# Two head groups share the context bank, and the first loads move to ScalarE's queue

## What was changed

The values are stored in pairs of heads, [head of an even group, zeros, head of an odd group], 9 columns each. A PV step of an even group multiplies by [values, zeros], one of an odd group by [zeros, values], and both add into 18 rows of a strip. E and T then come once for two groups, and the division takes two groups; the weights of Wv and Wo are permuted on the host to fit. The first loads of weights, of the rotations and of the positions of layer 0 are issued by ScalarE. The constants of the list scheduler (urgencies, head starts, holds) are other ones, so the order of all steps is another.

```diff
+SLOT = HD0 + 1
+PAIRS = H0 // 2
...
         if c == 0:
-            step(("FIRST",), 0, [("DGE", 2.5)], [("IN", 0)])
-        step(("ROT", c), .1, [("DGE", .4)], [("IN", c)])
-        step(("POSR", 0, c), .2 + c, [("DGE", 1.1)], [("ROT", c)] + ([stack_asked[c - 1]] if c else []))
+            step(("FIRST",), 0, [("ACT", 1.5)])
+        step(("ROT", c), .1, [("ACT", .5)], [("IN", c)])
+        step(("POSR", 0, c), .2 + c, [("ACT", 2.0)], [("ROT", c)] + ([stack_asked[c - 1]] if c else []))
         step(("POSR", 1, c), 4, [("DGE", 1.1)], [("M2", 3 + c)])
-    step(("DENSE",), .3, [("DGE", .4)], [("SW", 1, 2)])
+    step(("DENSE",), .3, [("ACT", .5)], [("SW", 1, 2)])
     for i in range(2):
...
-            deps += [("E", u - 1)] if st == 0 and u else []
+            deps += [("E", u - 1)] if st == 0 and u and not g % 2 else []
...
-        step(("E", u), 0, [("ACT", .38)], [pvs[-1]] + ([("T", u - 2)] if u >= 2 else []))
-        step(("T", u), 1, [("PE", .22), ("DVE", .3)], [("E", u)], "bank")
+        if g % 2:
+            step(("E", u), 0, [("ACT", .38)], [pvs[-1]] + ([("T", u - 4)] if u >= 4 else []))
+            step(("T", u), 1, [("PE", .22), ("DVE", .5)], [("E", u)], "bank")
...
-        vst = sb("vst", [P, 2, NT, H0, HD0 + 1])
+        vst = sb("vst", [P, 2, NT, PAIRS, 3, SLOT])
...
-        rz = sb("rz", [P, ABUF, TPC, GH])
+        rz = sb("rz", [P, 4, TPC, GH, 2])
...
-                if kind == "FIRST":
-                    load_weights(0)
-                if kind == "DENSE":
-                    load_dense(0)
-                if kind == "ROT":
-                    c = step[1]
-                    load(rot[:, :, cols(c)], rot_d[:, :, cols(c)], f"rot_in{c}")
-                if kind == "POSR":
+                if kind == "POSR" and step[1]:
...
-            pool.memset(vst[:, :, :, :, HD0:HD0 + 1].rearrange("p u t h o -> p (u t h) o"), 1.0)\
-                .then_inc(s("ones_set"), 1)
+            pairs = vst[:, :].rearrange("p u t h z d -> p (u t h) z d")
+            pool.memset(pairs[:, :, 0:3:2, HD0:HD0 + 1], 1.0).then_inc(s("ones_set"), 1)
+            pool.memset(pairs[:, :, 1, :], 0.0).then_inc(s("ones_set"), 1)
...
+            def load(dst, src, name):
+
+                act.dma_start(dst, src).then_inc(s(name), 16)
+
             for step in PLAN:
                 kind = step[0]
+                if kind == "FIRST":
+                    load(wall[:, 0, 0:WO], wall_d[0, :, 0:WO], "weights_in0")
+                    load(vc[:, 0], vc_d[0], "weights_in0")
+                    load(vb[:, 0], vb_d[0], "weights_in0")
+                if kind == "DENSE":
+                    load(wall[:, 0, WO:], wall_d[0, :, WO:], "dense_in0")
+                if kind == "ROT":
+                    c = step[1]
+                    load(rot[:, :, cols(c)], rot_d[:, :, cols(c)], f"rot_in{c}")
+                if kind == "POSR" and not step[1]:
+
+                    _, u, c = step
+                    for first, n, row, end_ in PROWS:
+                        load(kst[row:end_:2 if n > 2 else 1, u, c].rearrange("p h t -> p (h t)").bitcast(F32),
+                             pos_d[first:first + n, c], f"pos_in{u}_{c}")
...
-                    if u >= 2:
-                        filled(act, ("T", u - 2))
-                    act.activation(osb[:, u % 2, :], ctxb[:, 0:CW], ACT.Copy).then_inc(s("context_out"), 1)
+                    if u >= 4:
+                        filled(act, ("T", u - 4))
+                    act.activation(osb[:, u // 2 % 2, :], ctxb[:, 0:CW], ACT.Copy).then_inc(s("context_out"), 1)
...
-                        if u == 0:
+                        if u % 2:
+                            pass
+                        elif u == 0:
                             if fresh(pe, "context_zero", 1):
                                 pe.wait_ge(s("context_zero"), 1)
-                            if fresh(pe, "ones_set", 3):
-                                pe.wait_ge(s("ones_set"), 3)
+                            if fresh(pe, "ones_set", 4):
+                                pe.wait_ge(s("ones_set"), 4)
                         else:
-                            if fresh(pe, "context_out", u):
-                                pe.wait_ge(s("context_out"), u)
+                            if fresh(pe, "context_out", u // 2):
+                                pe.wait_ge(s("context_out"), u // 2)
                     if fresh(pe, "scores_free", STEP_B[("B", u, st)] + 1):
                         pe.wait_ge(s("scores_free"), STEP_B[("B", u, st)] + 1)
                     w = CW if st < keys_of(u) - 1 else P
                     for r in range(GH):
-                        mm = pe.matmul(ctxb[32 * r:32 * r + HD0 + 1, CW - w:CW], vst[:, l % 2, st, g * GH + r, :],
-                                       prob[:, n % PBUF, r, 0:w], start=(st == 0), stop=(st == keys_of(u) - 1))
+                        both = vst[:, l % 2, st, g // 2 * GH + r, g % 2:g % 2 + 2, :].rearrange("p z d -> p (z d)")
+                        mm = pe.matmul(ctxb[32 * r:32 * r + 2 * SLOT, CW - w:CW], both,
+                                       prob[:, n % PBUF, r, 0:w], start=(st == 0 and not g % 2),
+                                       stop=(st == keys_of(u) - 1 and g % 2 == 1))
                     mm.then_inc(s("context_done"), 1)
...
-                    if fresh(pe, "context_out", u + 1):
-                        pe.wait_ge(s("context_out"), u + 1)
+                    if fresh(pe, "context_out", u // 2 + 1):
+                        pe.wait_ge(s("context_out"), u // 2 + 1)
                     b = take_bank(pe, step)
                     for x in range(TPC):
-                        mm = pe.transpose(b[:, x * P:(x + 1) * P], osb[:, u % 2, x * P:(x + 1) * P], ident[:, :])
+                        mm = pe.transpose(b[:, x * P:(x + 1) * P], osb[:, u // 2 % 2, x * P:(x + 1) * P], ident[:, :])
                     mm.then_inc(s("bank_full"), 1)
...
-                        ins = dve.tensor_tensor(vst[:, l % 2, t, :, 0:HD0],
-                                                b[:, CW + x * P:CW + (x + 1) * P].rearrange("p (h d) -> p h d", d=HD0),
-                                                vb[:, l % 2, VB["bv"], :].rearrange("p (h d) -> p h d", d=HD0), ALU.add)
+                        ins = dve.tensor_tensor(vst[:, l % 2, t, :, 0:3:2, 0:HD0],
+                                                b[:, CW + x * P:CW + (x + 1) * P]
+                                                .rearrange("p (h e d) -> p h e d", h=PAIRS, e=2),
+                                                vb[:, l % 2, VB["bv"], :].rearrange("p (h e d) -> p h e d", h=PAIRS, e=2),
...
-                    v = bank_of(step)[:, 0:TPC * P].rearrange("p (t h d) -> p t h d", t=TPC, h=GH)
-                    dve.reciprocal(rz[:, u % ABUF], v[:, :, :, HD0]).then_inc(s("rz_ready"), 1)
-                    if fresh(dve, "rz_ready", u + 1):
-                        dve.wait_ge(s("rz_ready"), u + 1)
-                    dve.tensor_tensor(
-                        att[:, k % 2, :, g * GH * HD0:(g + 1) * GH * HD0].rearrange("p t (h d) -> p t h d", h=GH),
-                        v[:, :, :, 0:HD0], rz[:, u % ABUF].unsqueeze(3).to_broadcast([P, TPC, GH, HD0]),
-                        ALU.mult).then_inc(free(step), 1)
+                    v = bank_of(step)[:, 0:TPC * P].rearrange("p (t h d) -> p t h d", t=TPC, h=GH)[:, :, :, 0:2 * SLOT]\
+                        .rearrange("p t h (e d) -> p t h e d", e=2)
+                    z = rz[:, u // 2 % 4]
+                    dve.reciprocal(z, v[:, :, :, :, HD0]).then_inc(s("rz_ready"), 1)
+                    if fresh(dve, "rz_ready", u // 2 + 1):
+                        dve.wait_ge(s("rz_ready"), u // 2 + 1)
+                    out = att[:, k % 2, :, g // 2 * 2 * GH * HD0:(g // 2 + 1) * 2 * GH * HD0]\
+                        .rearrange("p t (h e d) -> p t h e d", h=GH, e=2)
+                    for x in range(TPC):
+                        ins = dve.tensor_tensor(out[:, x], v[:, x, :, :, 0:HD0],
+                                                z[:, x].unsqueeze(3).to_broadcast([P, GH, 2, HD0]), ALU.mult)
+                    ins.then_inc(free(step), 1)
...
+    paired = np.arange(D).reshape(NG // 2, 2, GH, HD0).transpose(0, 2, 1, 3).reshape(-1)
...
-        "wall": np.concatenate([wq[:, :, by_place], wq[:, :, swapped], wk[:, :, by_place], turned("Wv"), turned("Wo"), turned("W1"), w2], 2),
+        "wall": np.concatenate([wq[:, :, by_place], wq[:, :, swapped], wk[:, :, by_place], turned("Wv")[:, :, paired],
+                                turned("Wo")[:, paired], turned("W1"), w2], 2),
         "vc": np.stack(rows, 2),
-        "vb": np.broadcast_to(np.stack([a["L0_attn_" + n] for n in ("bv", "bo", "b2")], 1)[:, None],
+        "vb": np.broadcast_to(np.stack([a["L0_attn_bv"][:, paired], a["L0_attn_bo"], a["L0_attn_b2"]], 1)[:, None],
                               (LAYERS, P, 3, D)),
```

(48 more changed lines are left out.)

## The program it belongs to

```python
def _attn(xn, Wq, bq, Wk, bk, Wv, bv, Wo, bo, u):
    q, k, v = sh(xn @ Wq.T + bq), sh(xn @ Wk.T + bk), sh(xn @ Wv.T + bv)
    scores = jnp.einsum('bhqd,bhkd->bhqk', q, k)
    r = _pos_emb(S)
    rel = jnp.einsum('bhqd,ld->bhql', q + u[None, :, None, :], r)
    scores = (scores + _rel_shift(rel, S, S)) * HEAD_DIM ** (-0.5)
    scores = jnp.where(mask[None, None], NEG, scores)
    p = jax.nn.softmax(scores, axis=-1)
    ctx = jnp.einsum('bhqk,bhkd->bhqd', p, v).transpose(0, 2, 1, 3).reshape(B, S, D_MODEL)
    return ctx @ Wo.T + bo
```

## Baseline

| | us |
|---|---|
| median of 3 runs | 862.99 |
| the profiled execution | 864.5 |
| span of its slowest core, the one shown | 862.7 |
| PE (TensorE) busy | 784.6 |
| DVE (VectorE) busy | 586.1 |
| ACT (ScalarE) busy | 501.7 |
| POOL (GpSimd) busy | 149.1 |

### One profiled run, no edit

The page is one execution under the profiler, slowest core; times in us unless marked ns, Lnnn a source line. Parts: engine busy times, 40 slices in busy tenths (PEclk is TensorE's granted clock), DMA queues, the critical chain, the costliest instruction groups (busy, mean ns, idle before and its releaser), DMA issues.

```text
span 862.7 us, 18303 instructions; the slowest of 8 cores (856.1 to 862.7 us)
## 1 busy us (share of the span) xinstructions
PE 784.6 (91%) x7450; PEld 517.2 (60%) x7450; DVE 586.1 (68%) x1433; ACT 501.7 (58%) x730; POOL 149.1 (17%) x296
## 2 busy tenths in 40 slices
PE   3659999999998999999997999999999999888898
PEld 2426556567665565666665556666665667556577
DVE  4758777876687777777786777678788434367543
ACT  2105556666656757566665656667656774566652
POOL 4222122212113321121223212112201001000000
PEclk9968999999999999999999999999999999999999
DMA  4763322302011402020122210220300201000021
GB/s 117 178 151 101 91 73 65 84 2 79 8 50 39 129 9 76 11 76 2 50 84 55 83 31 18 69 100 2 83 2 2 82 1 43 15 1 1 1 56 38
DMA packets 34515, 46.57 MB, mean 54 GB/s; under 512 B 5850, under 2 KB 30320, under 8 KB 31472
## 3 DMA queue, kind: packets, MB, share of 16 engines
q1 hardware_dynamic: 34432, 45.41, 19.2%
HBM read 35.56 MB, written 9.57 MB: 52 GB/s over the span
## 4 chain that ended last, share of the span: by engine, by line
PE 70%; DVE 17%; ACT 6%; DMA 2%; issue 2%; POOL 1%; SPq 1%; DVEq 0%; POOLq 0%; ACTq 0%
PE ctxb L1142 13%; PE scores L1116 12%; PE bank L1083 10%; DVE mxb L1470 5%; PE bank L1183 4%; PE scores L1173 3%; DVE mxa L1470 3%; PE scores L1122 3%; PE bank L1092 3%; PE bank L1324 2%; ACT prob L916 2%; DVE xn L1395 2%; PE scores L1299 2%; PE bank L1151 2%; PE bank L1053 2%
## 5 line engine op out<-in xcount | busy, mean ns | idle before, releaser
L916 ACT ACTIVATE prob<-scores 128x1024 f32<-128x1024 f32 x320 | 289.6, 937 | 168.6 <-PE scores L1116 95.4
L1470 DVE TENSOR_REDUCE mxa<-bank 128x1 f32<-128x512 f32 (+3 forms) x352 | 208.6, 634 | 54.0 <-PE bank L1092 53.0
L1083 PE MATMUL bank<-kst,qst 96*128 96x512 bf16 (+1 forms) x640 | 193.4, 346 | 17.5 <-DMA kst<-scr 7.6
L1116 PE MATMUL scores<-qst,kst 98*128 98x256 bf16 (+1 forms) x1280 | 188.1, 263 | 0.7 <-ACT prob L916 0.6
L1470 DVE TENSOR_REDUCE mxb<-bank 128x1 f32<-128x512 f32 x256 | 164.5, 682 | 33.2 <-PE bank L1083 32.8
L1142 PE MATMUL ctxb<-prob,vst 128*9 128x256 f32 (+1 forms) x2560 | 152.4, 359 | 0.0
L1116 PEld LDWEIGHTS scores<-qst,kst 98*128 98x128 bf16 x1280 | 118.4, 98 | 36.0 <-issue 4.6
L1083 PEld LDWEIGHTS bank<-kst,qst 96*128 96x128 bf16 x640 | 60.9, 99 | 78.0 <-issue 23.8
L1092 PE MATMUL bank<-identb,bmask 128*128 128x128 bf16 x512 | 101.4, 226 | 0.0
L1142 PEld LDWEIGHTS ctxb<-prob,vst 128*9 128x9 f32 x2560 | 55.0, 90 | 69.7 <-issue 29.9
L1122 PE MATMUL scores<-bmask,identb 128*128 128x256 bf16 x256 | 67.7, 278 | 0.0
(11 more groups left out here) (194 smaller groups left out, 1068.3 us busy)
## 6 DMA issues: line engine op xcount, KB each, us to landing
scr<-parts SPq DMA_DIRECT2D x48, 128.0 KB, 1.9
qst<-scr SPq DMA_DIRECT2D x16, 384.0 KB
qst<-scr SPq DMA_DIRECT2D x16, 256.0 KB
wall<-in_moe SPq DMA_DIRECT2D x14, 224.0 KB, 2.6
scr<-parts SPq DMA_DIRECT2D x48, 64.0 KB, 1.8
kst<-scr SPq DMA_DIRECT2D x16, 192.0 KB
wall<-in_wall SPq DMA_DIRECT2D x4, 576.0 KB, 5.2
qst<-scr SPq DMA_DIRECT2D x16, 128.0 KB
```

The costliest lines, as they stand in the source:

```text
L916: act.activation(prob[:, e % PBUF, :, 0:w], scores[n % 2][:, :, 0:w], ACT.Exp, scale=SCALE0).then_inc(s("scores_free"), 1)
L1083: mm = pe.matmul(out[:, 0:whole].rearrange("p (j t) -> p j t", t=CW), queries, kst[0:KDOT, l % 2, k0 // CW:(k0 + whole) // CW, head, :], s ...
L1116: mm = pe.matmul(scores[n % 2][:, r, 0:w], kst[0:KMAX, l % 2, st // TPC, g * GH + r, st % TPC * P:(st % TPC + 1) * P], qst[0:KMAX, c, g * ...
L1470: ins = dve.tensor_reduce(out, bank_of(step)[:, 0:n * w].rearrange("p (h t) -> p h t", h=n), AX_X, ALU.max)
```

## A guess before measuring

The prediction took TensorE to bound the kernel between 75 and 708 us, and the sync engine's queue to carry the prologue's chain. It summed 863 - 11 (pairing) - 4 (loads) = 848 us, range 838 to 859.

## Timing with the edit

Run time went down by 0.86%.

The changed kernel takes 855.89 us (median of 9 runs) against 863.92 us for the kernel before, timed beside it. The ratio is 0.9914 with a 95% interval of 0.9886 to 0.9941: by it 7.4 us less, between 5.1 and 9.8. The profiled execution, 860.6 us, is the second longest of the nine. Its slowest core spans 858.8 us, the eight cores 848.5 to 858.8 (856.1 to 862.7 before).

The account below looks back on a forecast made before the run.

Parts of the forecast that it names:

- 11 from the pairing: Layers, on TensorE: halving the context bank's copies and the transposes behind them was counted as 11 us less.
- 4 from the loads: Prologue, sync engine's queue: three issues moved to ScalarE free 6.05 us, of which 4 us was counted.
- nothing from the order: Whole kernel: the new order of steps was counted as no change in time.
- the layer stretch is bound by TensorE: Between 75 and 708 us: TensorE is the limit, busy 190.7 of 200 us from 200 to 400 us.
- half of the transposes' 26.7 us of busy time: Transposes of the context bank on TensorE: half their busy time and half the wait before them make 16 us.
- the idle time before the transposes: TensorE's 5.6 us of waiting, mostly for the copy: half goes, though another wait takes some of the gap.
- what comes off in the layers comes off the kernel: Between 75 and 708 us: work taken from TensorE should come off the time almost whole.
- 18 columns of weights cost nothing: Context matmuls: their number stays 2048 of the wide form, each with 18 output rows for 9, charged at nothing.
- slow case: Context matmuls: wider weights no longer load behind matmuls, 7 ns more per load adding 18 us; about 873 us; slower 0.06.

## Review

### Why the prediction was wrong in size

The prediction said 848 us, 15 us less: 11 from the pairing, 4 from the loads, nothing from the order. Measured are 855.89 us, by the ratio 7.4 less. The direction and the range (838 to 859) held, and the size was twice too large. The main cause of the gain that was measured is the pairing: alone, in the old order of steps, it took 4.8 us off (ratio 0.9944). The shortfall lies in two terms: the pairing brought 4.8 us where 11 were counted, as the transposes were priced too high and not all that came off in the layers came off the kernel, and the moved loads brought nothing where 4 were counted. That the sum came as near as it did is in part luck: the pairing and the loads together, in the old order, brought 4.5 us (858.47 us, ratio 0.9948), and the rest came from the order, which was put at nothing.

- **That the layer stretch is bound by TensorE, so that work taken from it comes off: held.** With the pairing alone the stretch from the first to the last context matmul fell from 634.8 to 627.1 us, and on core 0 TensorE's busy time in it fell by as much, from 603.9 to 596.1 us.
- **That half of the transposes' 26.7 us of busy time and half of the 5.6 us of idle time before them is 16 us, of which 11 count: failed by size.** A step of two transposes shows 0.42 us of busy time, 13.3 us for the 32 steps that the change leaves out. With all 64 pairs made twice the kernel took 11.5 us more, 0.18 us a pair; by that the 32 pairs are worth 5.7 us. With the 32 pairs left out the layer stretch fell by 7.7 us, or by some 8.4 if the 0.7 us that the wider weights alone add there is put back, 0.24 to 0.26 us a pair. Both are below the 11 us, and why the two differ wasn't shown. The chain of waits of the kernel before would not have given the price: a pair stands there with 0.22 to 0.46 us. The Trainium skill, page "Perfetto Trace Analysis", section "Identifying the Most-Contended Engine", warns that TensorE's busy share is a poor measure of how close it is to its roofline, because pipelined instructions look smaller in the trace; this trace agrees with the warning but not with its direction, as a pair looked larger than it was worth, 0.42 us of busy time against 0.18 to 0.26 us of time.
- **That the idle time before the transposes would come off too: failed.** It fell from 5.6 to 2.4 us with the pairing alone, but the step behind the last group of a chunk then waited longer for the division of two groups: 1.8 us of idle time before it became 3.9, and the transposes of normalized rows waited 0.9 us more (core 0). So 3.0 of the 3.2 us came back as other waits, and TensorE's idle time in the layer stretch did not fall at all (30.1 to 30.9 us).
- **That what comes off in the layers comes off the kernel: not all of it.** Of the 7.7 us the kernel kept 4.8. The first context matmul came 1.8 us later, with some 1.3 us of scatter in that figure, and the part behind the last one took 1.5 us longer: behind a wait of 3.4 us there, eight transposes took 1.97 us at a granted clock of 0.50, where seven of the eight cores of the kernel before took 1.1 us at full clock. One core of the kernel before shows the same 1.97 us; whether the pairing brings this loss in every execution isn't shown.
- **That 18 columns of weights cost nothing: near enough in the layers, not in the sum.** With the wider weights alone the load took 97 in place of 90 ns and the context matmuls 136.8 in place of 135.8 us, but the kernel was 1.8 us slower (0.8 to 2.9). The 1.17 us fill of zeros stands on GpSimd ahead of its steps of the first normalization, the second of which started at 5.05 us in place of 4.19 (core 0). The prediction's slow case, loads that no longer hide, didn't come.
- **That the moved loads free 6.05 us of a queue and bring 4: failed.** Alone they brought nothing (ratio 1.002, 0.9987 to 1.0053). The block was on the chain of waits, but behind it stood a limit of nearly the same length: on core 0 the stack of the second chunk of tokens (its split keys, written to DRAM and read back stacked) landed 9.7 us after its issue, and the positions, once moved, 11.1 us after theirs, with the DMA engines 0.75 to 0.82 busy between 20 and 52 us. In the old order ScalarE reached the issue only behind its own step at 34 us, and issuing it at 27 us instead changed which transfer came last, but neither let the scores start earlier (49.0 against 48.7 us) nor shortened the time. On the other side of the prologue the first tokens, which the sync engine still loads, could be used at 4.4 us in place of 3.05 with the loads moved alone (medians of eight cores); the weights are then issued beside them, and that the two contend is argued from the order of issue, not tried by itself. No run had the new order with the loads left on the sync engine, so what the move brings in that order stays open. The Trainium skill, page "DMA: Bandwidth & Descriptors", section "Issuing engines are not separate DMA queues", has loads from several engines run on the same 16 DMA engines, so that only issue time is saved; the trace agrees, with 189 GB/s before and 203 with the loads moved in that stretch.
- **That the new order is worth nothing: failed by some 3 us, to the other side.** Pairing and loads in the old order took 858.47 us (ratio 0.9948), the changed kernel 855.89 (0.9914); the intervals overlap a little. The gain lies ahead of the layers: the first context matmul comes at 65.8 us with the new order and at 70.1 with the old. In the layers the new order gains nothing, 628.6 against 628.5 us on the four cores where TensorE waits 0.8 us or less for the loads of layer 1, once ten matmuls of the last part that it moves there are taken off. On the other four, in the profiled execution, TensorE waited 2.0 to 3.7 us for what layer 1 loads and then ran for some microseconds at a granted clock of 0.50. What in the new order does which was not taken apart, and stays open.

### What to carry to other kernels

Price an instruction on a pipelined engine by the time that a second copy of it adds, and by a run that leaves it out, not by its group's busy time divided by its count: here the busy time said 0.42 us a pair, the pieces of the chain of waits 0.22 to 0.46, and the runs 0.18 to 0.26. Before you move DMA issues to another queue, look at what is waited for behind the last issue: here transfers landed some 10 us after it with the DMA engines about four fifths busy, and the queue's own 6 us block was worth nothing that could be measured. And look at what the new queue waits for itself before it comes to the issue. Don't put a new order of all steps at nothing: here it was worth some 3 of 7.4 us.

### What the runs showed of the hardware

- A second pair of 128x128 f32 transposes behind the first added 0.18 us to the time, and 32 pairs left out took off some 7.7 to 8.4 us, 0.24 to 0.26 us each, while the profile shows each transpose with 270 to 290 ns of busy time.
- With 18 columns in place of 9, an f32 weight load of the context matmuls took 97 ns in place of 90, and the matmuls' group grew by 1.0 of 135.8 us. The 2560 loads of 97 ns show 60.1 us of busy time together, about a quarter of their sum, so the loads overlap.
- After TensorE had waited 3.3 us for a load on core 2 of the changed kernel, its granted clock was 0.50 (1.2 GHz) from 108 to 114 us, and four matmuls took 2.05 us, where they took 0.86 on core 4 at 1.00.
- A fill of 128x1152 f32 on GpSimd took 1.17 us, a fill of 128x256 f32 with a stride 0.54 us.
